# Attention scores of the last stage in four row tiles of 32 rows instead of two of 64

### What is the reference?

```python
# x (32, 56, 256); ctx_2048 (32, 1500, 256); NH = 16 heads of XD = 16
q, k, v = proj(layernorm(x), Wq, bq), proj(ctx, Wk, bk), proj(ctx, Wv, bv)
scores = jnp.einsum('bhsd,bhtd->bhst', q, k) / sqrt(XD)
scores = jnp.clip(scores, -50.0, 50.0)
scores = jnp.where(attend, scores, -50.0)      # -10000 clipped to -50
probs = softmax(scores, axis=-1)
ctx = jnp.einsum('bhst,bhtd->bhsd', probs, v)
```

### Which lines change?

The score matmuls contract 32 rows (2 heads) at a time, in four row tiles on banks 0 to 3; each has 112 moving columns instead of 224. Each matmul still loads 125 columns of keys as its weights, so a step has 48 weight loads and 48 matmuls instead of 24 and 24. Both tiles i of a step now lie in the same four banks, side by side (448 columns of a bank), so the scores of a step wait for both exponentials of the step before, and the exponentials wait for both tiles of scores. The spread queries have 2 x 2 x 56 columns instead of 2 x 4 x 56. The exponential reads 125 x 896 elements as before, as 4 x 224 instead of 2 x 448.

```diff
-QW = 4 * T
+QW = NH * S // 4
-HALVES = 2
-HPH = NH // KT // HALVES
+ROW_TILES = 4
+HPH = NH // KT // ROW_TILES
...
-        PB = sb("PB", [TK, PB_RING, 2, KT, QW])
+        PB = sb("PB", [TK, PB_RING, 2, ROW_TILES, QW])
...
-            half, at = divmod(rest, HPH)
-            return half, slice((m * HPH + at) * S, (m * HPH + at + 1) * S)
+            r, at = divmod(rest, HPH)
+            return r, slice((m * HPH + at) * S, (m * HPH + at + 1) * S)
...
+                    if n:
+                        pe.wait_ge(exp_done, 2 * n)
                     for i in range(2):
-                        if n:
-                            pe.wait_ge(exp_done, 2 * n - 1 + i)
                         tokens = slice((2 * (n % 2) + i) * TK, (2 * (n % 2) + i + 1) * TK)
                         for m in range(KT):
                             for a, c in ((0, 0), (0, 1), (1, 0)):
-                                for half in range(HALVES):
-                                    rows = slice(half * P // HALVES, (half + 1) * P // HALVES)
-                                    mm = nc.tensor.matmul(bank[2 * i + half][0:TK, m * HPH * S:(m + 1) * HPH * S], KX[a][j % K_RING][rows, m, tokens],
+                                for r in range(ROW_TILES):
+                                    rows = slice(r * P // ROW_TILES, (r + 1) * P // ROW_TILES)
+                                    mm = nc.tensor.matmul(bank[r][0:TK, (i * KT + m) * HPH * S:(i * KT + m + 1) * HPH * S], KX[a][j % K_RING][rows, m, tokens],
                                                           QS[c][b % 2][rows, m, :, :], start=(a == c), stop=(a == 1))
                         mm.then_inc(s_done, 1)
...
+                    act.wait_ge(s_done, 2 * n + 2)
                     for i in range(2):
-                        act.wait_ge(s_done, 2 * n + i + 1)
                         if n >= PB_RING and i == 0:
                             act.wait_ge(pv_done, n - PB_RING + 1)
                         at = b * TILES + 2 * u + i
-                        nc.scalar.activation(PB[:, n % PB_RING, i, :, :], banks[0:TK, 2 * i:2 * i + KT, 0:QW], ACT.Exp,
+                        nc.scalar.activation(PB[:, n % PB_RING, i, :, :], banks[0:TK, 0:ROW_TILES, i * QW:(i + 1) * QW], ACT.Exp,
                                              scale=SCL[:, at:at + 1], bias=BIA[:, at:at + 1]).then_inc(exp_done, 1)
```

More of the change, by code:

```diff
@@ L1356, in values_product @@
                                 h = 4 * k + c
-                                half, columns = head_columns(h)
+                                r, columns = head_columns(h)
                                 mm = nc.tensor.matmul(bank[O_BANK][c * 32:(c + 1) * 32, k * S:(k + 1) * S],
-                                                 context.V[n // 2 % V_RING][:, t, h * VH:h * VH + 32], PB[:, n % PB_RING, i, half, columns],
+                                                 context.V[n // 2 % V_RING][:, t, h * VH:h * VH + 32], PB[:, n % PB_RING, i, r, columns],
                                                  start=(u == 0 and i == 0 and k == 0), stop=(u == STEPS - 1 and i == 1), skip_group_check=True)
@@ L1837, in tables @@
         "select": ((part[:, None] == part[None, :] // 32 * 32 + XD)[:, None, :] * np.array([1e-8, 1.0])[None, :, None]).astype(np.float32),
-        "diag4": ((part[:, None] % (P // HALVES)) // XD == np.arange(HPH)[None, :]).astype(np.float32),
+        "diag4": ((part[:, None] % (P // ROW_TILES)) // XD == np.arange(HPH)[None, :]).astype(np.float32),
     }
```

### Where does the old version spend its time?

How to read it: one execution, slowest core, us unless ns; L and a number is a source line. 1 busy time by engine, 2 the same in 40 slices (tenths; PEclk the granted TensorE clock), 3 DMA queues, 4 the chain that set the end, 5 groups by cost and what they waited for, 6 DMA issues and landing times.

```text
span 242.6 us, 7767 instructions; the slowest of 8 cores (240.7 to 242.6 us)
## 1 busy us (share of the span) xinstructions
PE 228.4 (94%) x3358; PEld 188.7 (78%) x3358; DVE 153.8 (63%) x291; ACT 134.6 (55%) x261; POOL 93.8 (39%) x102
## 2 busy tenths in 40 slices
PE   7799997999999988899999999999999999999973
PEld 2587996577777767789889988898889888885462
DVE  2139685255645336856586598866875989655784
ACT  2155623663355524666686666666646565679181
POOL 1031663356654322862522596245444093000001
PEclk9799997999999999999999999999999999999998
DMA  5999387002300226522043040405000000000001
GB/s 86 286 231 251 108 246 250 24 0 50 84 4 6 78 84 200 146 87 83 6 170 87 4 168 5 170 6 174 3 3 3 3 3 0 7 3 7 0 0 38
DMA packets 12277, 19.19 MB, mean 79 GB/s; under 512 B 1239, under 2 KB 10068, under 8 KB 12244
## 3 DMA queue, kind: packets, MB, share of 16 engines
q1 hardware_dynamic: 12244, 18.71, 26.9%
HBM read 18.48 MB, written 0.23 MB: 77 GB/s over the span
## 4 chain that ended last, share of the span: by engine, by line
PE 49%; DVE 7%; ACT 4%; issue 2%; DVEq 0%; ACTq 0%
PE banks L1336 13%; PE banks L156 11%; PE banks L169 10%; PE banks L1358 9%; DVE xa_X L1705 2%; PE banks L1386 2%; PE banks L1374 1%; ACT xa_PB L1514 1%; PE banks L1415 1%; PE banks L1315 1%; DVE xa_PB L1640 1%; PE banks L1440 1%; DVE xa_V L191 1%; ACT L1592 1%; ACT xa_RAW L1546 0%
## 5 line engine op out<-in xcount | busy, mean ns | idle before, releaser
L1514 ACT ACTIVATE xa_PB<-banks,xa_BIA,xa_SCL 125x896 f32<-125x896 f32 x48 | 50.1, 1095 | 32.3 <-PE banks L1336 31.9
L134 POOL TENSOR_TENSOR all_CW<-all_CTX,all_CH 128x500 fp32r<-128x500 f32 x24 | 31.9, 1331 | 54.8 <-ACT all_CH L129 54.6
L1640 DVE TENSOR_SCALAR xa_PB<-xa_PB 125x1792 f32<-125x1792 f32 (+1 forms) x25 | 28.4, 1134 | 28.2 <-ACT xa_PB L1514 28.1
L169 PE MATMUL banks<-all_WVhigh,all_CH 128*125 128x256 f32 x96 | 28.1, 293 | 0.0
L169 PE MATMUL banks<-all_WVlow,all_CH 128*125 128x256 f32 x96 | 27.0, 281 | 0.0
L169 PE MATMUL banks<-all_WVhigh,all_CW 128*125 128x256 f32 x96 | 26.9, 280 | 0.0
L156 PE MATMUL banks<-all_CH,all_WKhigh 128*128 128x500 f32 x48 | 21.1, 439 | 0.5 <-PEq L466 0.5
L822 ACT ACTIVATE la_PE<-banks,la_NM 112x112 f32<-112x112 f32 x32 | 10.9, 352 | 19.1 <-DVE la_NM L933 19.1
L169 PEld LDWEIGHTS banks<-all_WVhigh,all_CH 128*125 128x125 f32 x96 | 17.8, 185 | 2.2 <-issue 1.3
L156 PE MATMUL banks<-all_CW,all_WKhigh 128*128 128x500 f32 x48 | 18.6, 388 | 0.0
L156 PE MATMUL banks<-all_CH,all_WKlow 128*128 128x500 f32 x48 | 18.6, 387 | 0.0
(11 more groups left out here) (240 smaller groups left out, 601.3 us busy)
## 6 DMA issues: line engine op xcount, KB each, us to landing
all_CTX<-in_ctxT SPq DMA_DIRECT2D x12, 500.0 KB, 3.9
xa_RAW<-in_w_gating SPq DMA_DIRECT2D x4, 512.0 KB, 5.2
la_QUT<-in_W_quT SPq DMA_DIRECT2D x4, 384.0 KB, 10.3
la_QUT<-in_W_o SPq DMA_DIRECT2D x3, 512.0 KB, 6.4
xa_RAW<-in_w_linear SPq DMA_DIRECT2D x2, 512.0 KB, 5.3
la_KUA<-in_ku SPq DMA_DIRECT2D x1, 520.0 KB, 7.9
la_WVO<-in_W_qr SPq DMA_DIRECT2D x2, 256.0 KB, 9.5
la_WVO<-in_W_qr SPq DMA_DIRECT2D x4, 128.0 KB, 9.8
```

Source lines behind the costliest of these rows:

```text
L134: nc.gpsimd.tensor_tensor(self.CW[:, j % 2, kt, :], self.CTX[:, j % 2, kt, :], self.CH[:, j % 2, kt, :], ALU.subtract).then_inc(self.low, 1)
L169: mm = nc.tensor.matmul(v_bank[0:TK, i * H:(i + 1) * H], parts[a][:, j % 2, kt, tokens], self.WV[c][:, kt, :], start=(kt == 0 and a == c), ...
L1514: nc.scalar.activation(PB[:, n % PB_RING, i, :, :], banks[0:TK, 2 * i:2 * i + KT, 0:QW], ACT.Exp, scale=SCL[:, at:at + 1], bias=BIA[:, at: ...
L1640: nc.vector.tensor_scalar(e, e, E_HI, E_LO, ALU.min, ALU.max).then_inc(clipped, 1)
```

### How long did it take before?

| | |
|---|---|
| time, median of 3 runs | 244.26 us |
| time of the profiled execution | 244.45 us |
| its span, slowest core (others 240.7 to 242.5) | 242.6 us |
| PE matmul busy | 228.4 us (94%) |
| DVE busy | 153.8 us (63%) |
| ACT busy | 134.6 us (55%) |
| GpSimd (POOL) busy | 93.8 us (39%) |
| granted TensorE clock, mean | 0.983 |
| the steps, from the first score to the last one | 99.3 to 218.6 us |
| share of the chain that ended last: PE / score line L1336 | 49% / 13% |

### Did it help?

Slower: a run takes 4.1% more time than it did.

The changed kernel took 254.14 us (median of 4 runs, 253.70 to 254.25) against 244.35 us: 1.0408 times as long, 95% interval 1.0377 to 1.0439. It is 9.8 us slower.

What follows compares the result with a forecast made beforehand. The prediction took TensorE as the bound: about 18 steps saving 0.6 us each, 10.8 us, less what VectorE's pace in two steps and fuller engines keep, left 8.5 us saved and 235.8 us, range 231 to 248 us.

Steps and rivals of the forecast that it cites:

- TensorE is the bound: Middle steps: the chain of waits holds only TensorE work, 5.41 us a step, of which the scores take 1.50 us.
- Row tiles load side by side: Score matmuls: the two weight loads of a pair are merged in 0.19 us, about the length of one.
- A group of four takes 0.058 us, the scores 0.9 us: Scores: twelve quads at the value product's 0.058 us, plus 0.2 us, make about 0.9 us a step, 0.6 us less.
- In the last four steps the gain is used up: Last four steps, without projections: a step can't be shorter than about 0.9 + 2.4 = 3.3 us, so nothing is gained.
- The rival, loads passing one after the other: Scores: a quad takes 0.216 us, 24 steps lose 1.3 us each, about 277 us; slower by over 1% had chance 0.20.

### Why was the prediction wrong?

It forecast 235.8 us (231 to 248 us), 8.5 us faster. The kernel took 254.14 us, 9.8 us slower. The main cause is that each step now has one set of score banks instead of two: the scores wait for both exponentials of the step before, which leaves TensorE idle wherever no projections stand in between, and its granted clock falls behind those idle times (0.87, 0.65 and 0.60 in three stretches of the last steps, where it was 1.00 before). With extra matmuls in the idle places, the same kernel with the same waits kept a clock of 1.00 in its last steps and took 247.95 us instead of 254.14 us. So about 6 us of the loss are the clock. By the timelines of the slowest cores the rest is made up of about 1.2 us of waits at the first step and 2.3 us in the last four, less 0.6 us that the scores gain, plus 0.8 us that the extra matmuls cost themselves.

- **"TensorE is the bound" in the middle of the steps: right.** The step went from 5.41 to 5.35 us as its scores went from 1.50 to 1.45 us, and the exponentials stayed hidden.
- **"Row tiles load side by side": right.** Four loads of 32-row tiles are merged in 0.19 us, the length of one, and a single 32-row tile takes as long as four, 0.109 us.
- **"A group of four takes 0.058 us, the scores 0.9 us": this step failed, and with it the whole gain.** 0.058 us was taken from the value product, whose matmuls load 32 weight columns; the score matmuls load 125. Its four tiles are also not row tiles: each contracts 125 rows, and they stand side by side in the columns, as this line of the kernel before has it (rows x weight columns, then rows x moving columns):

```profile
167.44 0.99 PE L1358 MATMUL banks<-xa_PB,all_V 125*32 125x56 f32 x64
```

With score loads of 64 columns four row tiles took 0.058 us, with 32 columns 0.052 us, with 125 columns 0.109 us, and halving the moving columns from 112 to 56 changed neither the first nor the last. What was halved was the streaming, and the streaming was not the limit. It was not even before: with half of the moving columns left out and everything else as in the kernel before, the time was 243.70 us against 244.56 us. The pair's 0.109 us could be read both ways, as 224 columns streamed (an estimate of 0.10 us, from the projections, whose matmuls stream 500 columns every 0.225 us) or as one load, and the prediction took the first without a row that told them apart. The gain was 0.05 us a step, not 0.6 us: from step 2 to step 19 it came to 0.6 us (96.28 to 95.67 us), where the prediction counted 10.8 us over about 18 steps.

- The Trainium skill, TensorE: Matmul & The Clock Gate, "LDWEIGHTS (loading the stationary operand)", has a load take its number of columns divided by 1.2, in ns, and as long with 32 rows as with 128. For these fp32r loads the traces agree: an estimate by that rule is 104 ns for 125 columns and 53 ns for 64, and 109 ns and 58 ns were measured.
- **"In the last four steps the gain is used up": too mild.** The prediction priced a step there at no less than 3.3 us: 0.9 us of scores and 2.4 us for the exponentials. The 2.4 us were about right (2.27 us measured), the 0.9 us were 1.48 us, and the distance from one step's scores to the next became 3.75 us at full clock, where the kernel before came down to 2.64 us. So the term there was a loss and not nothing: with the joint waits alone and a clock of 1.00 these four steps took 15.7 us, against 13.4 us before.
- **The first step was left out of the sum.** No projection lies between the scores of steps 0 and 1 either. TensorE idled there for 2.25 us instead of 0.60 us, and the clock fell behind it: from step 0 to step 2 the kernel took 10.9 us instead of 8.0 us.
- **The clock was left out altogether.** The joint waits alone, on the banks and tiles of before, cost 5.5 us (249.61 against 244.13 us): the clock fell at the first step and stayed at 1.00 in the last ones. Halved moving columns alone left the time as it was (243.70 against 244.56 us, within the noise): they saved 0.9 us in the middle, and on four of the eight cores lost 1.5 us at the first step, where the clock fell. Both together cost 9.3 us (253.82 against 244.56 us), with a clock of 0.84, 0.67 and 0.57 in three stretches from 205 to 226 us, where the change had 0.87, 0.65 and 0.60. So the rest of the loss comes from the two at once, idle times and scores that stream 112 columns where they streamed 224 in the same 0.109 us. Between these 9.3 us and the 9.8 us of the change 0.5 us is left, less than the noise, for the row tiles of 32 rows and the 48 instructions.
- **The rival, loads passing one after the other (about 277 us), did not come true.** The time ended on its side for another reason.

### What carries over to other kernels?

Packing matmuls in more row tiles shortens the streaming, not the weight load: before counting on it, compare the time of one load of that many weight columns and that type with the distance between groups, and take the rate of a stream only from matmuls with the same weight shape. When a new layout gives up double buffering in PSUM, look for the steps without other TensorE work, the first and the last ones, and price the wait there. Where TensorE idles, price the clock behind it too: a few matmuls of no use in the wait can be worth more than the wait. They must end before the wait does: here they added 0.8 us in the last steps.

### What did the runs show of the hardware?

- A weight load of 125 fp32r columns spaces the matmuls 0.109 us apart, in every form that ran: one, two or four row tiles of 32 rows with 112 columns moving, four of them with 56, two of 64 rows with 112 or 224. It is 0.87 ns a column. The bf16 loads of the feed-forward part (128 columns, 112 columns moving) follow each other in 0.056 us (16 in 0.89 us), 0.43 ns a column. There an estimate by the rule of the Trainium skill named above, TensorE: Matmul & The Clock Gate, "LDWEIGHTS (loading the stationary operand)", is 107 ns; the measurement decides, and it bears the rule out for the fp32r loads alone.
- At the lower of the two clock levels (1.2 GHz) the distance is 0.21 us, twice 0.109 us, so in these runs the load goes by TensorE's clock. In the changed kernel, where the granted clock is 0.50 (220.4 to 222.9 us):

```profile
221.05 0.45 PE L1336 MATMUL banks<-xa_QShigh,xa_KXhigh 32*125 32x112 f32 x4
221.26 0.44 PE L1336 MATMUL banks<-xa_QSlow,xa_KXhigh 32*125 32x112 f32 x4
```

- Two kernels with nearly the same idle times in the last steps (5.72 us of PE busy in the same 7 us on the slowest core of each) had clocks of 1.00 and 0.84. They differed only in the moving columns of the score matmuls, 224 and 112. From 205 to 226 us all eight cores of the first kept 1.00, and all eight of the second fell below it; when they fell differed from core to core.
